# The depthwise convolution of a state-space layer: from eight VectorE operations to eight TensorE products

### What is the reference?

```python
DC = 4; DI = 256
xz = jnp.einsum('bld,ed->ble', x, W_in)
x_in, z = jnp.split(xz, 2, axis=-1)
xc = jnp.transpose(x_in, (0, 2, 1))
xc = jax.lax.conv_general_dilated(xc, conv_w, window_strides=(1,), padding=[(DC - 1, 0)],
                                  dimension_numbers=('NCH', 'OIH', 'NCH'), feature_group_count=DI)
xc = xc + conv_b[None, :, None]
xc = jax.nn.silu(jnp.transpose(xc, (0, 2, 1)))
ssm = jnp.einsum('bld,ed->ble', xc, W_x)        # B, C and dt of the scan
...
h = A_bar * h + x_t[:, :, None] * (B_t[:, None, :] * dtb)   # scan over the tokens
y_t = jnp.einsum('bds,bs->bd', h, C_t)
...
y = (y + xc * D) * jax.nn.silu(z)
return jnp.einsum('bld,od->blo', y, W_out)
```

### What does the change do?

The taps of each half and each shift are written once onto the diagonal of a 128 x 128 matrix, by eight DVE operations at the start of the stage, and PE waits for these ahead of its first product. In each turn, PE then multiplies `pad`, shifted by j columns, with the four diagonal matrices of a half and sums in PSUM, in the banks from which ACT has copied `pad`. ACT takes the SiLU from PSUM. In PE's order the eight products stand between `levels(i - 1)` and `selections(i)`. The DVE operations and the tile `conv` are gone.

```diff
-        conv = sb("conv", [P, CH, 2, S])
+        taps = sb("taps", [P, CH, DC, P])
...
-        ps_in, ps_z = ps[:, 0:2, :], ps[:, 2:4, :]
+        ps_in, ps_z, ps_conv = ps[:, 0:2, :], ps[:, 2:4, :], ps[:, 0:2, :]
...
+            def convolution(i):
+
+                pe.wait_ge(*pad_ready(i))
+                for n in range(CH):
+                    for j in range(DC):
+                        last = nc.tensor.matmul(ps_conv[:, n, :].rearrange("p (s t) -> p s t", s=2), taps[:, n, j, :],
+                                                pad[:, n, :, j:j + S], start=j == 0, stop=j == DC - 1)
+                last.then_inc(conv_ready.sem, 1)
...
             pe.wait_ge(wdt_ready.sem, 1)
+            pe.wait_ge(taps_ready.sem, 1)
             turned(0)
...
                 if i > 0:
                     levels(i - 1)
                 if i < NI:
+                    convolution(i)
                     selections(i)
...
-                        last = nc.scalar.activation(u[i % 2][:, n, :], conv[:, n, :, :].rearrange("p s t -> p (s t)"), ACT.Silu,
+                        last = nc.scalar.activation(u[i % 2][:, n, :], ps_conv[:, n, :], ACT.Silu,
...
+            for n in range(CH):
+                for j in range(DC):
+                    last = nc.vector.tensor_scalar(taps[:, n, j, :], m.ident, m.ss_conv_w[:, n * DC + j:n * DC + j + 1], None,
+                                                   ALU.mult)
+            last.then_inc(taps_ready.sem, 1)
...
-                if i < NI:
-
-                    dve.wait_ge(*pad_ready(i))
-                    for j in range(DC):
-                        for n in range(CH):
-                            tap, src = m.ss_conv_w[:, n * DC + j:n * DC + j + 1], pad[:, n, :, j:j + S]
-                            if j == 0:
-                                last = nc.vector.tensor_scalar(conv[:, n, :, :], src, tap, None, ALU.mult)
-                            else:
-                                last = nc.vector.scalar_tensor_tensor(conv[:, n, :, :], src, tap, conv[:, n, :, :], ALU.mult,
-                                                                      ALU.add)
-                            if j < DC - 1:
-                                done = steps.done(last)
-                        if j < DC - 1:
-                            dve.wait_ge(*done)
-                    last.then_inc(conv_ready.sem, 1)
```

More of the change, by code:

```diff
@@ L1787, in state_space @@
         pad_ready, conv_ready, u_ready, z_ready = sem("pad_ready"), sem("conv_ready"), sem("u_ready"), sem("z_ready")
+        taps_ready = sem("taps_ready")
         dt_done, dt_taken, bc_done, b_ready = sem("dt_done"), sem("dt_taken"), sem("bc_done"), sem("b_ready")
```

### What did one profiled run look like?

One profiled execution on the slowest core, in us unless ns is written; L12 is line 12 of the kernel. 1 busy time (PEld: TensorE's weight loads), 2 busy tenths in 40 slices (PEclk: granted clock), 3 DMA queues, 4 the chain that ended last, 5 costly groups with the idle time before them and its releaser, 6 DMA issues. The chain is left out here.

```text
span 1994.2 us, 33528 instructions
## 1 busy us (share of the span) xinstructions
PE 1385.2 (69%) x10252; PEld 925.4 (46%) x10252; DVE 1049.1 (53%) x3594; ACT 819.5 (41%) x2080; POOL 471.2 (24%) x710
## 2 busy tenths in 40 slices
PE   4999468884772999999973888757446558342583
PEld 2556224443441777777761444434224445232452
DVE  2666356675333555555554566552447643278423
ACT  2455125552332666666651465423245222211232
POOL 1111211111672000000002111137523235211353
PEclk9999668995995999999995799869867769766597
DMA  5000300000114100000000000011200011100111
GB/s 172 13 13 11 116 3 6 8 3 28 47 48 125 32 3 3 3 3 3 3 0 8 7 5 8 0 43 52 73 1 1 2 35 38 43 16 0 34 37 56
DMA packets 55360, 54.76 MB, mean 27 GB/s; under 512 B 7912, under 2 KB 46320, under 8 KB 55280
## 3 DMA queue, kind: packets, MB, share of 16 engines
q1 hardware_dynamic: 47344, 37.49, 6.1%
q0 software_dynamic: 7936, 16.27, 2.8%
HBM read 30.34 MB, written 15.93 MB: 23 GB/s over the span
## 5 line engine op out<-in xcount | busy, mean ns | idle before, releaser
L454 POOL DMA_INDIRECT rows_y<-e_yb,e_p_index x124 | 122.1, 985 | 121.2 <-ACT e_yb L2299 79.2
L448 POOL DMA_INDIRECT e_xg<-rows_x,e_p_index x124 | 121.6, 980 | 116.3 <-DVE e_p_index L414 79.8
L1104 ACT ACTIVATE lt_wts<-lt_psum_keys 128x768 f32<-128x768 f32 x128 | 104.2, 814 | 98.7 <-PE lt_psum_keys L953 98.7
L1214 DVE TENSOR_REDUCE lt_mx<-lt_psum_rows 128x2 f32<-128x256 f32 x144 | 60.7, 422 | 123.1 <-PE lt_psum_rows L953 123.1
L1383 PE MATMUL e_psum_bank<-e_W,e_tT 128*128 x156 | 91.2, 668 | 44.4 <-ACT e_tT L1435 41.6
L1670 ACT ACTIVATE at_wts<-at_masked,at_nmax 128x128 f32<-128x128 f32 (+1 forms) x256 | 113.0, 445 | 4.1 <-DVE at_nmax L1719 3.2
L2343 DVE TENSOR_SCALAR e_hT<-e_psum_bank,e_b 128x128 f32<-128x128 f32 x184 | 51.8, 344 | 119.2 <-PE e_psum_bank L2234 119.2
L1485 DVE TENSOR_TENSOR e_hid<-e_silu,e_psum_bank 128x256 f32<-128x256 f32 x78 | 32.8, 421 | 147.2 <-ACT e_silu L1445 147.2
L1714 DVE COPY at_wtsT<-at_psum_bank 128x384 f32<-128x384 f32 x128 | 71.3, 557 | 73.8 <-ACT at_sizes L1662 55.1
L1215 DVE TENSOR_REDUCE lt_mx<-lt_psum_rows 128x2 f32<-128x512 f32 x144 | 97.9, 680 | 0.0
L200 POOL TENSOR_TENSOR at_var<-at_mv,eps 128x2 f32<-128x2 f32 x8 | 1.6, 194 | 388.3 <-DVE at_mv L193 388.3
(11 more groups left out here) (435 smaller groups left out, 3827.9 us busy)
## 6 DMA issues: line engine op xcount, KB each, us to landing
e_y<-rows_y SPq DMA_DIRECT2D x24, 256.0 KB, 4.2
lt_xin<-tokens SPq DMA_DIRECT2D x20, 128.0 KB, 2.0
rows_x<-tokens SPq DMA_DIRECT2D x1, 2496.0 KB, 14.2
e_W<-in_L_ffn_w SPq DMA_DIRECT2D x2, 1024.0 KB, 7.3
rows_x<-e_tn SPq DMA_DIRECT2D x8, 256.0 KB, 2.3
e_W<-in_L_ffn_W SPq DMA_DIRECT2D x1, 2048.0 KB
rows_x<-e_xn SPq DMA_DIRECT2D x8, 256.0 KB, 2.3
e_xg<-rows_x,e_p_index POOLq DMA_INDIRECT x124, 2.5
```

Source lines behind the costliest of these rows:

```text
L448: self.nc.gpsimd.indirect_dma_start(self.xg[b % SLOTS][:], None, self.m.rows_x, at)\
L454: self.nc.gpsimd.indirect_dma_start(self.m.rows_y[0:self.places.K * ROWS_X, :], at, self.yb[b % STORES][:], None)\
L1104: nc.scalar.activation(wts[:, n % 4, :, :], key_unit[:, :, 0:3 * P], ACT.Exp, scale=float(DL) ** -0.5).then_inc(key_free.sem, 1)
```

### How long did it take before?

| what | value |
|---|---|
| time before, median of 3 runs | 2004.03 us (1994.79 to 2006.84) |
| the profiled execution, its own time | 1996.19 us |
| span of the profiled execution | 1994.2 us |
| busy over the span: PE, DVE, ACT, POOL | 1385.2, 1049.1, 819.5, 471.2 us |
| state-space stage, from 1459 to 1600 us of the span | 141.00 us |
| busy in that stage: PE, DVE, ACT, POOL | 80.67, 91.30, 62.06, 40.27 us |
| mean granted PE clock in that stage | 0.75 of full speed |
| the convolution's DVE operations | 8 at 478 to 487 ns, 24 at 737 to 1530 ns |

### Faster or slower?

Run time went up by 0.8%.

The kernel took 2017.34 us (median of 6 runs, 2015.0 to 2018.82) against 2001.28 us before (6 runs, 1994.79 to 2006.84). The ratio is 1.008 with a 95% interval of 1.0057 to 1.0103: slower by 16 us.

The account below looks back on a forecast made before the run. The path was taken to run from `cp` through `levels` and convolution, now in series on PE, to `u` and `selections`: net 3.2 us in three turns, 9.6, plus the first turn, about 12.5 us; 2016 us, range 2003 to 2028.

Parts of the forecast that it names:

- The series of levels and products: Between `cp` and `u`, PE runs `levels`, then the convolution in about 7.2 us; `u` starts 4.1 us later in each turn.
- What comes back: In `selections`, dt's product, 1.97 us at clock 0.50, runs at full clock behind the convolution: about 0.9 us less per turn.
- DVE's relief: DVE loses 6.6 us of convolution, which brings nothing: its masking then runs under PE's convolution, off the path.
- The first turn: Without levels, 7.2 us of products end 2.9 us later, less 0.9; diagonals ahead of PE's first product add about 1 us.
- a way to the other side: Not slower: the convolution keeps PE's clock full through `levels` and all `selections`, returning about 4 us a turn; 2003 us.

### Why was the prediction right in its direction and short in its terms?

**The main cause.** The kernel became slower because the convolution moved from an engine that ran it beside the `levels` products to the engine that runs those products, behind them. Between the end of the factors `cp` and the SiLU output `u`, the path grew from 5.4, 8.7 and 8.7 us to 11.2, 14.7 and 15.7 us in the three turns that have levels. With the eight products one place earlier in PE's order, ahead of the levels, and nothing else changed, the stage fell from 158.5 to 150.9 us (141.4 before the change). With the SiLU also ahead of ACT's copies it fell to 145.1 us, and the kernel took 2001.3 us, no longer told from the kernel before. With half of the products left out the stage took 144.5 us.

The order also changed the clock, which is a part of the loss. With the products ahead of the levels, both together took 32.3 us in the three turns, against 39.9 after the change (1.4 us of the difference is a standstill of PE within the levels that did not recur). Had they been that short in the order of the change, the three gaps would have grown by about 11 us in place of 18.7: an estimate from these pieces of what the series alone costs.

**The series of levels and products** was the prediction's central step, and it held. Its size did not: it was put at 4.1 us a turn and measured 5.8, 6.0 and 6.9. The step took the convolution to run at the full clock, 7.2 us, right behind levels of 4.8 us. That length was read from the only levels before the change that ran wholly at 1.00; the two ahead of them had run at 0.66 and 0.50, which cost at most 0.3 us there, because `u` had to wait for DVE's convolution anyway. The clock of the convolution held for the first two turns (7.0 us at a granted clock of 1.00). In the last two, the clock was 0.61 and 0.50 over the levels ahead, the first products ran at 0.50, and the convolution took 8.2 and 9.0 us. The levels took 5.7 us in the third turn, 1.5 us of it a standstill that was absent there before, and 5.9 us in the fourth. Beyond the sum these are 0.9 and 1.1 us of levels and 1.0 and 1.8 us of convolution. In the second turn the gap is larger for another reason: before the change DVE had begun there to convolve as soon as `cp` ended and needed only 5.2 us, against 6.6 in the turn from which the estimate was read.

A product of 512 columns in float32 took 0.88 us at the full clock, eight of them 7.03 us. The Trainium skill, FP8 and Floating Point Precision, section TensorE Precision Notes, says that true FP32 needs four passes through the array; four times 512 columns at 2.4 GHz would be 0.85 us, an estimate by that page, and the trace agrees.

**What comes back.** The prediction expected 0.9 us a turn from dt's product at the full clock. That product did fall from 1.97 to 1.08 us. But from `u` to the end of `cp` the turns gained 0.9, 1.9, 1.5 and 1.3 us. In the last three the later products of `selections` are faster too, so that the products behind them (`mixed`), on which DVE waits ahead of `cp`, end earlier: DVE waited there 2.4, 1.8 and 1.2 us before, and 0.95, 0.95 and 0.56 after. In the kernel before, with DVE still convolving and PE kept busy by products whose results are not used, the second and third turns gained 1.8 and 1.4 us: this is the clock. That DVE's relief brings nearly nothing held: with those unused products the same pieces lasted 17.8 us in both turns, and after the change 17.7.

**The first turn**, which has no levels, was put at 2.9 us later for the products, 0.9 back and about 1 us for the diagonals, 3.0 in all. It measured 4.0 later and 0.9 back, 3.1. The diagonals delayed PE's first product by 2.1 us, but the copy that follows it by 0.9 only, since before the change ACT waited there for GpSimd's clearing of tiles anyway.

**The sum.** Predicted 9.6 us for three turns, measured 14.1; predicted 12.5 us for the stage, measured 17.1; predicted 2016 us, measured 2017.34, where the median of before had moved down from 2004.03 to 2001.28 us with more runs. That the time came so close is luck: added to the lower median, the same 12.5 us give 2013.8. The mechanism and the first turn were right; the term that was mis-sized is the gap from `cp` to `u` in the three turns with levels, too small by 1.7 to 2.8 us a turn, and the return was too small by 0.4 to 1.0 us. The prediction also named a way to the other side: the clock would stay full through `levels` and all of `selections` and give back about 4 us a turn. `selections` did run at 1.00, but `levels` at 0.57, 0.61 and 0.50, and the return was at most 1.9 us.

### What carries over to other kernels?

Before work moves to an engine that is idle in the profile, see what that engine does between the two waits that bound the path: the idle time counts only where the instruction order lets the work reach it. Here PE's idle time lay behind the levels and waited for `u`, which the moved work itself had to release; the same products one place earlier cost the stage 9.5 us in place of 17.1, and with the SiLU moved too 3.7. Price a product by the clock that the stretch ahead of it leaves, not by the best row of its shape, and read that clock in every turn: before the change three of the four levels ran below the full clock on average (0.66, 0.50 and 0.50), where DVE's convolution hid it in the first two.

### What did the runs show that was not expected?

In the fourth turn after the change PE had records of work for 4.49 of 6.05 us of `levels`, and yet the granted clock was 0.50 over the whole of it. Ahead of it PE had idled 2.82 us, behind two wide projections, and the clock fell in that idle time (1.00 up to 1559.0, 0.53 from there to the start of `levels`). It came back only within the dense 512-column products of the convolution (0.50 from 1565.5 to 1567.5, 1.00 from 1570.0). With the convolution moved ahead of the levels the clock was 1.00 over both, and the levels of that turn took 3.2 us in place of 5.9, of which 1.4 us are a standstill that was absent then. The Trainium skill, TensorE: Matmul & The Clock Gate, Part 1, says that the throttled state is the default and that activity releases it. The trace agrees for the dense products.

What decided over the clock of `levels` stays open. Before the change, the levels of the same turn followed the same two projections and the same 2.82 us of idle time, and ran wholly at 1.00. In the second turn after the change the clock rose from 0.50 to 1.00 still inside `levels` (0.50 from 1499.5 to 1500.5, 1.00 from 1501.0 to 1501.6), ahead of any dense product. So neither the idle time ahead nor the small products alone explain the 0.50 of the fourth turn.

Inside `levels` PE stood still for 1.4 and 1.5 us in two turns, with no wait that the profile shows ("issue", 1.38 us in the turn shown above), before the change too (1.51 us). The DMA share in these stretches was 0.00. No run here shows their cause.
